# A selective-scan block whose scan tiles change the order of their 128 partitions

## The chip, the core and the metric

The kernel runs on one core of a Trainium2 chip. The metric is the device time of one execution in microseconds, as the median of several runs. The engines are named PE (TensorE, with PEld for its weight loads), DVE (VectorE), ACT (ScalarE), POOL (GpSimd) and SP (SyncE, which here only issues transfers).

## The reference

A batch of 32 sequences of 512 tokens by 256 features goes through one attention layer with a gated feed-forward part, three Mamba layers (l = 0, 1, 2), and a layer of eight experts. What matters here is the state-space scan in each Mamba layer, with D = 256 features and N = 16 states for each:

```
proj = xc @ wx
delta = softplus(proj[..., :D]);  Bi = proj[..., D:D + N];  Ci = proj[..., D + N:]
A = -exp(a_log)
a_bar = exp(delta[..., None] * A)
b_bar = delta[..., None] * Bi[:, :, None, :]
def step(h, inp):                      # over the 512 tokens
    a, bb, xt, ct = inp
    h = a * h + bb * xt[..., None]
    y = sum(h * ct[:, None, :], axis=-1) + dskip * xt
    return (h, y)
```

## The kernel before

**Tiles of the scan.** A (sequence, layer) pair is one phase, so there are 96. Its 256 x 16 feature-state pairs are scanned as 32 tiles of 128 partitions by 512 tokens. A tile holds 32 features (Q = 32) and 4 states. There are two halves of 128 features (h or bh), four blocks of 32 features in a half (b), and four groups of four states (g). Before the change, partition p of a tile is state p // 32 and feature p % 32 of its block: state first, feature last.

**Work of a unit.** A unit (u, or n within its phase, 0 to 15) is a pair of tiles, that is two blocks with the same four states. DVE or POOL makes the drive, state = urep * brow (L1174 on DVE for the four units of OWN, L1388 on POOL for the other twelve). ACT makes the decay, dk = exp(drep * aneg) (L932, with aneg as a scale for each partition). DVE scans (L1181). POOL weighs the result with crow (L1376). PE sums over the four states with the 0/1 matrix sum4 (L684), which maps 128 partitions to 32 features. Five state buffers (NR = 5) go round; a drive waits until PE has summed the unit that held its buffer.

**Transfers.** Four things reach the tiles through memory. drep and urep hold delta and delta*x of one half, spread so that each partition has the row of its feature (all four blocks side by side, 1 MB each). m_put writes delta and the input to du_dram (L589), and m_spread reads them back in four transfers of 256 KB (L604); they are called the puts and the spreads. brow and crow hold the rows of B and C of four states, one row for each partition (256 KB); m_keep writes the 32 rows of a phase to bc_dram (L610), and rows_of describes the source of each row transfer (issued at L574 and L583). A pair of units shares a brow and a crow, each double-buffered, so a phase has eight of each and a row transfer is issued when the pair two before it is done with the buffer. The attention part has transfers of its own: qk_parts is written (L636) and then read back into qst and kst by twelve transfers that write 16 partitions each (L642, L644).

**Order.** All transfers are issued by SP on one queue, in a fixed order, and a wait of SP holds back all that follows. Each engine runs a list of steps written by hand. UNITS gives the offset of each unit's steps, BEGIN, CHAIN and DURING those of a Mamba phase's own steps, EXPERT and PLACE those of the expert layer and of the attention part of another sequence, which are laid between the units. Three phases (one turn) carry one sequence's attention part and one sequence's expert layer, so there are 32 turns with the steady pattern. The first scan starts once the first attention part and its projections are done.

Of the kernel before, what the change touches and what calls it, by code (L numbers as in the profile page):

```python
# [7 lines left out]
ALU = mybir.AluOpType  # L8
ACT = mybir.ActivationFunctionType
AX = mybir.AxisListType  # L10

P = 128
# [5 lines left out]
def layered_block_kernel(nc, x, attn_norm_w, ffn_norm_w, Wq, Wk, Wv, Wo, Wg, Wu, Wd, m_norm_w, Win, conv_w,  # L18
# [8 lines left out]
    B, T, D = x.shape  # L27
# [8 lines left out]
    FT = -(-FF // P)  # L36
    FR = FF - (FT - 1) * P
    NE, _, EH = W1.shape
    ET = NE * EH // P
    G = NS // 2  # L40
# [6 lines left out]
    Q = P // 4  # L47
# [4 lines left out]
    with ctx:  # L52
        def sb(name, shape, dt=F32):
            return ctx.enter_context(nc.sbuf_tensor(name, shape, dt))
# [3 lines left out]
        def sem(name):  # L58
            s = ctx.enter_context(nc.semaphore(name))
            sems.append(s)  # L60
            return s
# [22 lines left out]
        aneg = sb("aneg", [P, NL, NG, NBK])  # L84
        b1c = sb("b1c", [P, ET])

        ident = sb("ident", [P, P])
        identb = sb("identb", [P, P], BF16)
        mean_w = sb("mean_w", [P, P])
        sum4 = sb("sum4", [P, Q])  # L90
# [7 lines left out]
        drep = [sb(f"drep{k}", [P, 4, T]) for k in range(2)]  # L98
        urep = [sb(f"urep{k}", [P, 4, T]) for k in range(2)]
# [46 lines left out]
        bc_dram = nc.dram_tensor("bc_rows", [B * NL, 2 * NS, T], F32).ap()  # L146
        du_dram = nc.dram_tensor("delta_input", [2, 2, HF, P, T], F32).ap()
# [5 lines left out]
        def gate_tile(m):  # L153
# [16 lines left out]
        loads = [  # L170
            (win[:], Win.rearrange("l (h p) n -> p l h n", p=P)),
            (wxd[:], Wx.rearrange("l (h p) n -> p l h n", p=P)),
            (wout[:], Wout.rearrange("l (h p) n -> p l h n", p=P)),
            (wq[:], Wq[0].rearrange("(h p) n -> p h n", p=P)),
            (wk[:, :, 0:P // 2], Wk[0].rearrange("(h p) n -> p h n", p=P)),
            (wk[:, :, P // 2:P], Wk[0].rearrange("(h p) n -> p h n", p=P)),
            (wv[:], Wv[0].rearrange("(h p) n -> p h n", p=P)),
            (wg[:], Wg[0].rearrange("(h p) n -> p h n", p=P)),
# [21 lines left out]

        for l in range(NL):
            for n in range(4):
                loads.append((aneg[n * Q:(n + 1) * Q, l].rearrange("p g b -> p g b"),
                              A_log[l].rearrange("(b d) (g n) -> n d g b", d=Q, n=4)[n]))

        for j in range(4):
# [4 lines left out]
        with nc.Block() as block:  # L211
            @block.sync
            def _(sp):
                for dst, src in loads:
                    with nc.allow_non_contiguous_dma(reason="small columns, once"):
                        sp.dma_start(dst, src).then_inc(s_load, 16)
# [38 lines left out]
            @block.vector  # L255
            def _(dve):
                count = [0]

                def link(ins):
                    count[0] += 1  # L260
                    ins.then_inc(s_dve0, 1)
                    dve.wait_ge(s_dve0, count[0])

                for k in range(3):
                    dve.memset(epsc[:, k:k + 1], (EPS_RMS, EPS_LN, 1.0)[k])
                for e in range(NE):
                    dve.memset(rank_w[:, :, e], float(NE - e))
                dve.memset(dk[:, :, 0:1], 0.0)
                dve.memset(delta_pad[:, :, 0:KC - 1], 0.0)
                dve.memset(vp[:], 1.0)  # L270
                dve.memset(qst[KR:P].bitcast(F32), 0.0)
                link(dve.memset(kst[KR:P].bitcast(F32), 0.0))
                dve.memset(kst[KR:KR + 1, :, :], 1.0)
                dve.wait_ge(s_pool0, 6)
                for e in range(2):
                    dve.tensor_reduce(side[:, e:e + 1], ident[:].rearrange("p (j e i) -> p e j i", e=2, i=HD)[:, e],
                                      AX.XY, ALU.add)

                dve.tensor_reduce(sum4[:], ident[:].rearrange("p (j i) -> p i j", i=Q), AX.X, ALU.add)

                dve.wait_ge(s_load, 16 * len(loads))
                for h in range(HF):
                    for w, c in ((wq, anw), (wk, anw), (wv, anw), (wg, fnw), (wu, fnw)):
                        link(dve.tensor_scalar(w[:, h, :], w[:, h, :], c[:, h:h + 1], None, ALU.mult))
                    for l in range(NL):
                        link(dve.tensor_scalar(win[:, l, h, :], win[:, l, h, :], mnw[:, l, h:h + 1], None,
                                               ALU.mult))
                dve.wait_ge(s_ae, 1)
                dve.tensor_scalar(aneg[:], aneg[:], -1.0, None, ALU.mult)

                dve.wait_ge(s_b1, 1)
                for m in range(ET):
                    for a in range(P // EH):
                        rows = slice(a * EH, (a + 1) * EH)
                        e = m * (P // EH) + a
                        dve.tensor_tensor(b1c[rows, m:m + 1], b1c[rows, m:m + 1],
                                          mb[rows, m * NE + e:m * NE + e + 1], ALU.add)
                for h in range(HF):
                    for e in range(NE):
                        dve.tensor_scalar(w1[:, h, e * EH:(e + 1) * EH], w1[:, h, e * EH:(e + 1) * EH],  # L300
                                          lns[:, h, e:e + 1], None, ALU.mult)
# [32 lines left out]
        d_in = [sem("d_in0"), sem("d_in1")]  # L334
        u_in = [sem("u_in0"), sem("u_in1")]
# [100 lines left out]
        def made(u, own):  # L436

            e, n = divmod(u, NS)
            k = e * len(OWN) + sum(1 for j in OWN if j < n)
            return k if own else u - k  # L440
# [9 lines left out]
        def tiles_of(n):  # L450

            return n // 8, n % 8 // 2, 2 * (n % 2)
# [104 lines left out]
        def sp_program(sp):  # L557

            def rows_of(e, first, n):
                g = tiles_of(n)[1]  # L560
                return bc_dram[e, first + 4 * g:first + 4 * g + 4, :].rearrange(
                    "n (o t) -> n o t", o=1).broadcast_to([4, Q, T])

            def u_rows_b(e, l, n, u, half):
                if half or n % 2:
                    return
                c = u // 2
                if n == 0:
                    sp.wait_ge(m_kept, 16 * (e + 1))
                if c >= 2:  # L570
                    sp.wait_ge(u_driven, made(2 * (c - 1), False))
                    if made(2 * (c - 1), True):
                        sp.wait_ge(u_made, made(2 * (c - 1), True))
                sp.dma_start(brow[c % 2][:], rows_of(e, 0, n)  # L574
                             ).then_inc(b_in[c % 2], 16)

            def u_rows_c(e, l, n, u, half):
                if half or n % 2:
                    return
                c = u // 2  # L580
                if c >= 2:
                    sp.wait_ge(u_weighed, 2 * (c - 1))
                sp.dma_start(crow[c % 2][:], rows_of(e, NS, n)  # L583
                             ).then_inc(c_in[c % 2], 16)
# [7 lines left out]
            def m_spread(i, l, k, h):  # L592
                e = RANK[i, l]
                sp.wait_ge((d_out, u_out)[k][h], 16 * (e + 1))
                if e > 0:
                    last = NS * (e - 1) + 8 * (h + 1)
                    if k == 0:
                        sp.wait_ge(u_decay, HF * last)
                    else:
                        sp.wait_ge(u_driven, made(last, False))  # L600
                        if made(last, True):
                            sp.wait_ge(u_made, made(last, True))
                for j in range(4):
                    sp.dma_start((drep, urep)[k][h][j * Q:(j + 1) * Q], du_dram[e % 2, k, h].rearrange(  # L604
                        "(b p) t -> p b t", p=Q)).then_inc((d_in, u_in)[k][h], 16)

            def m_keep(i, l):
                e = RANK[i, l]
# [816 lines left out]
```

## Time and profile before

| | before |
|---|---|
| median of 3 runs | 9549.7 us (9536.67 to 9552.53) |
| the profiled execution, its own time | 9535.16 us |
| its span, first to last instruction | 9533.3 us |
| PE, DVE, ACT, POOL busy | 77%, 76%, 56%, 68% |
| the queue's packets, as a share of 16 DMA engines' span | 46.9% |
| moved by the queue | 1088.51 MB |
| mean granted clock of TensorE | 0.877 |

The span is that of one profiled execution. Busy shares are averages over the span, so an engine at 76% can still set the pace in one stretch and be idle in another. The DMA share of a stretch is the mean busy share of 16 DMA engines; it can read a little above 1.

### The profile page before, as it was taken

The page shows a single profiled execution, that of the slowest core. Times are in us where ns is not written, and L with a number is a line of the kernel's source. Part 1 is how long each engine was busy: PE and PEld are TensorE (multiplying, and loading weights), DVE is VectorE, ACT ScalarE, POOL GpSimd, SP SyncE. Part 2 cuts the span into 40 slices and gives each one's busy share as a digit, 9 for nine tenths or more (in the row PEclk, how much of TensorE's full clock was granted, in tenths as well). Part 3 has the DMA queues.
Part 4 walks back from the last instruction along what each step waited for, and adds up shares of the span by engine and source line. Part 5 has one row for each costly group of instructions (what it writes and reads, how often), then busy time and mean ns, then how long its engine had stood idle before and what let it go on. Part 6 is the DMA issues. An engine that isn't in the chain of part 4 may idle for free.

```text
span 9533.3 us, 91191 instructions
## 1 busy us (share of the span) xinstructions
PE 7340.5 (77%) x29328; PEld 2724.9 (29%) x29328; DVE 7225.0 (76%) x8477; ACT 5376.3 (56%) x8387; POOL 6463.2 (68%) x2701
## 2 busy tenths in 40 slices
PE   5677788777778777788777788877788877788854
PEld 2222233222223222333222233322232322233311
DVE  2477887877878777878777778777878777778774
ACT  2455566555566565566565566565556565556542
POOL 0376676766777766777766677766677766677684
PEclk8788899888899888899888899888889888889876
DMA  2345544545554444454445454445554444554441
GB/s 51 72 118 123 120 122 116 124 110 122 122 125 118 119 113 119 120 127 117 117 117 121 118 128 117 116 118 120 122 123 115 116 119 119 122 123 121 110 121 53
DMA packets 664080, 1094.34 MB, mean 115 GB/s; under 512 B 73816, under 2 KB 208656, under 8 KB 663568
## 3 DMA queue, kind: packets, MB, share of 16 engines
q1 hardware_dynamic: 663600, 1088.51, 46.9%
q8 instruction: 232, 3.80, 0.2%
q14 instruction: 248, 2.03, 0.1%
HBM read 909.53 MB, written 178.78 MB: 114 GB/s over the span
## 4 chain that ended last, share of the span: by engine, by line
DMA 23%; issue 20%; POOL 19%; PE 18%; DVE 10%; SPq 6%; ACT 4%; POOLq 0%; DVEq 0%; ACTq 0%
POOL state L1376 11%; DMA crow<-bc_rows 11%; POOL state L1388 8%; DMA brow<-bc_rows 8%; PE mb L662 6%; SPq L604 4%; PE hb L662 3%; DVE state L1181 3%; PE hb L771 2%; DMA delta_input<-delta_pad 2%; DMA qk_parts<-parts 2%; DVE parts L1303 2%; DVE state L1174 1%; PE hb L667 1%; PE yb L684 1%
## 5 line engine op out<-in xcount | busy, mean ns | idle before, releaser
L1376 POOL TENSOR_TENSOR state<-state,crow 128x1024 f32<-128x1024 f32 x1536 | 3705.0, 2420 | 1076.7 <-DVE state L1181 814.2
L1181 DVE TENSOR_TENSOR_SCAN state<-dk,state 128x512 f32<-128x512 f32 x3072 | 3656.1, 1212 | 677.3 <-POOL state L1388 332.2
L1388 POOL TENSOR_TENSOR state<-urep,brow 128x1024 f32<-128x1024 f32 x1152 | 2819.4, 2448 | 1933.2 <-DMA brow<-bc_rows 1317.3
L932 ACT ACTIVATE dk<-drep,aneg 128x511 f32<-128x511 f32 x3072 | 2084.8, 686 | 1680.6 <-DVE state L1181 1667.4
L684 PE MATMUL yb<-state,sum 128*32 128x512 f32 x6144 | 927.4, 679 | 434.2 <-POOL state L1376 434.2
L827 PE MATMUL hb<-kst,qst 96*128 96x128 bf16 (+3 forms) x2048 | 609.6, 362 | 650.4 <-DMA kst<-qk_parts 403.0
L1303 DVE TENSOR_REDUCE parts<-hb 128x1 f32<-128x128 f32 (+3 forms) x2048 | 843.4, 479 | 318.3 <-PE hb L829 315.4
L662 PE MATMUL mb<-xn,win 128*128 128x512 f32 x1536 | 845.7, 678 | 63.7 <-DVE xn L1202 45.5
L662 PE MATMUL mb<-xc,wxd 128*128 128x512 f32 (+1 forms) x1152 | 690.2, 731 | 264.7 <-DVE delta_pad L1219 161.7
L1108 ACT ACTIVATE prob<-hb 128x512 f32<-128x512 f32 (+1 forms) x1408 | 716.4, 559 | 82.7 <-PE hb L850 67.0
L1174 DVE TENSOR_TENSOR state<-urep,brow 128x1024 f32<-128x1024 f32 x384 | 648.2, 1688 | 0.0
L848 PE MATMUL hb<-qst,kst 128*128 128x512 bf16 (+3 forms) x2048 | 528.9, 307 | 117.5 <-ACT prob L1108 98.5
L662 PE MATMUL mb<-sz,wout 128*128 128x512 f32 x768 | 465.3, 737 | 125.0 <-DVE resid L1195 95.8
L956 ACT ACTIVATE delta_pad<-mb 128x512 f32<-128x512 f32 x192 | 114.8, 598 | 745.4 <-PE mb L662 742.6
L1211 DVE SCALAR_TENSOR_TENSOR mb<-delta_pad,cw,mb 128x512 f32<-128x512 f32 x576 | 433.2, 752 | 133.7 <-ACT mb L972 120.0
L827 PEld LDWEIGHTS hb<-kst,qst 96*128 96x128 bf16 x2048 | 216.1, 109 | 1085.5 <-DVE parts L1303 563.4
L829 PE MATMUL hb<-identb,maskk 128*128 128x128 bf16 x2048 | 510.9, 254 | 0.0
L662 PEld LDWEIGHTS mb<-xn,win 128*128 128x128 f32 x1536 | 293.6, 211 | 462.4 <-issue 322.8
L684 PEld LDWEIGHTS yb<-state,sum 128*32 128x32 f32 x6144 | 127.3, 114 | 999.7 <-POOL state L1376 686.3
L863 PE MATMUL hb<-prob,vp 128*32 128x512 f32 (+3 forms) x4096 | 382.8, 445 | 18.2 <-ACT parts L1117 17.6
L850 PE MATMUL hb<-maskk,identb 128*128 128x128 bf16 x2048 | 391.1, 220 | 0.0
L662 PE MATMUL hb<-hxn,wg 128*128 128x512 f32 (+1 forms) x768 | 371.5, 622 | 21.9 <-DVE hxn L1342 21.9
(161 smaller groups left out, 9677.1 us busy)
## 6 DMA issues: line engine op xcount, KB each, us to landing
drep<-delta_input SPq DMA_DIRECT2D x768, 256.0 KB, 5.5
urep<-delta_input SPq DMA_DIRECT2D x768, 256.0 KB, 8.3
brow<-bc_rows SPq DMA_DIRECT2D x768, 256.0 KB
crow<-bc_rows SPq DMA_DIRECT2D x768, 256.0 KB
qst<-qk_parts SPq DMA_DIRECT2D x192, 256.0 KB, 9.3
delta_input<-delta_pad SPq DMA_DIRECT2D x192, 256.0 KB, 5.0
delta_input<-mA SPq DMA_DIRECT2D x192, 256.0 KB, 4.0
qk_parts<-parts SPq DMA_DIRECT2D x32, 1152.0 KB, 8.7
```

What stands on the lines that cost most here:

```text
L662: last = pe.matmul(dst, w[:, h, cols:cols + n], src[:, h, :], start=(h == 0), stop=(h == HF - 1))
L684: last = pe.matmul(yb[k * Q:(k + 1) * Q, bh, :], sum4[:], state[(u - 1 + k // 2) % NR][:, k % 2, :], start=False, stop=(g == NG - 1))
L827: pe.matmul(hb[:, b, col:col + n], qst[0:KR, h, c * P:n], kst[0:KR, h // 4, 0:n], start=True, stop=False)
L829: last = pe.matmul(hb[:, b, col + n - P:col + n], maskk[:], identb[:], start=False, stop=True)
L848: pe.matmul(hb[:, w % 2, k * n:(k + 1) * n], kst[:, a, c * P:(c + 1) * P], qst[:, 4 * a + head, c * P:T], start=True, stop=False)
L932: act.activation(dk[:, half, 1:T], drep[bh][:, b + half, 1:T], ACT.Exp, scale=aneg[:, l, g, k:k + 1]).then_inc(u_decay, 1)
L1108: act.activation(v[:, heads[0] * n:(heads[-1] + 1) * n], hb[:, w % 2, 0:len(heads) * n], ACT.Exp, scale=SCALE).then_inc(h_p, 1)
L1174: dve.tensor_tensor(state[u % NR][:], urep[bh][:, b:b + 2, :], over_halves(brow[c % 2][:]), ALU.mult).then_inc(u_made, 1)
L1181: dve.tensor_tensor_scan(v, dk[:, half, :], v, 0.0, ALU.mult, ALU.add).then_inc(u_scanned, 1)
L1303: last = dve.tensor_reduce(mx[:, c, h:h + 1], hb[:, b, col:col + (c + 1) * P], AX.X, ALU.max)
L1376: pool.tensor_tensor(v[:], v[:], over_halves(crow[c % 2][:]), ALU.mult).then_inc(u_weighed, 1)
L1388: pool.tensor_tensor(state[u % NR][:], urep[bh][:, b:b + 2, :], over_halves(brow[c % 2][:]), ALU.mult).then_inc(u_driven, 1)
```

## The change

The partitions of a scan tile are put in the other order: partition p becomes feature p // 4 of the block and state p % 4. Four places follow. The loads of aneg go to every fourth partition. sum4 is built with the other index inside. A row transfer's source is now "four adjacent rows, and that 32 times", with the 32 repeats outermost. A spread's four transfers are cut by block and not by state: each writes one block into all 128 partitions, every source row four times in succession. The number of transfers and their bytes are as before, and so are the waits and the order of work.

```
-                loads.append((aneg[n * Q:(n + 1) * Q, l].rearrange("p g b -> p g b"),
+                loads.append((aneg[n:P:4, l].rearrange("p g b -> p g b"),
                               A_log[l].rearrange("(b d) (g n) -> n d g b", d=Q, n=4)[n]))
...
-                dve.tensor_reduce(sum4[:], ident[:].rearrange("p (j i) -> p i j", i=Q), AX.X, ALU.add)
+                dve.tensor_reduce(sum4[:], ident[:].rearrange("p (i j) -> p i j", i=Q), AX.X, ALU.add)
...
             def rows_of(e, first, n):
                 g = tiles_of(n)[1]
-                return bc_dram[e, first + 4 * g:first + 4 * g + 4, :].rearrange(
-                    "n (o t) -> n o t", o=1).broadcast_to([4, Q, T])
+                return bc_dram[e:e + 1, first + 4 * g:first + 4 * g + 4, :].broadcast_to([Q, 4, T])
...
-                for j in range(4):
-                    sp.dma_start((drep, urep)[k][h][j * Q:(j + 1) * Q], du_dram[e % 2, k, h].rearrange(
-                        "(b p) t -> p b t", p=Q)).then_inc((d_in, u_in)[k][h], 16)
+                for b in range(4):
+                    sp.dma_start((drep, urep)[k][h][:, b, :], du_dram[e % 2, k, h, b * Q:(b + 1) * Q, :].rearrange(
+                        "d (o t) -> d o t", o=1).broadcast_to([Q, 4, T])).then_inc((d_in, u_in)[k][h], 16)
```

## Rows read from the trace of the kernel before

**Rows 1.** The page: span, busy engines, and the chain that ended last.

```profile
span 9533.3 us, 91191 instructions
...
PE 7340.5 (77%) x29328; PEld 2724.9 (29%) x29328; DVE 7225.0 (76%) x8477; ACT 5376.3 (56%) x8387; POOL 6463.2 (68%) x2701
...
DMA 23%; issue 20%; POOL 19%; PE 18%; DVE 10%; SPq 6%; ACT 4%; POOLq 0%; DVEq 0%; ACTq 0%
POOL state L1376 11%; DMA crow<-bc_rows 11%; POOL state L1388 8%; DMA brow<-bc_rows 8%; PE mb L662 6%; SPq L604 4%; PE hb L662 3%; DVE state L1181 3%; PE hb L771 2%; DMA delta_input<-delta_pad 2%; DMA qk_parts<-parts 2%; DVE parts L1303 2%; DVE state L1174 1%; PE hb L667 1%; PE yb L684 1%
```

**Rows 2.** POOL's waits: who waited for whom, us in total, times, longest.

```profile
POOL state L1388 <- DMA brow<-bc_rows: 1317.3, 210, 286.6
POOL state L1376 <- DVE state L1181: 814.2, 333, 7.8
POOL state L1388 <- PE yb L684: 615.6, 198, 6.5
POOL state L1376 <- DMA crow<-bc_rows: 261.7, 169, 6.2
```

**Rows 3.** Busy time in stretches; last: clock, DMA share, GB/s. Rows; spreads; q, k; weights.

```profile
4973.00:4977.00 4.00, 3.34 (x8) 1.44 (x8) 3.93 (x5) 3.72 (x5) 3.75 (x3) 1.00 0.26 100
4804.50:4810.50 6.00, 2.71 (x12) 0.56 (x11) 4.99 (x5) 4.48 (x8) 6.00 (x4) 0.89 1.06 216
4842.00:4854.00 12.00, 2.47 (x12) 0.68 (x4) 6.41 (x6) 3.35 (x6) 4.65 (x2) 0.70 1.15 115
12.00:17.00 5.00, 0.00 (x0) 0.00 (x0) 0.00 (x0) 0.00 (x0) 0.00 (x0) 1.00 1.07 369
```

**Rows 4.** The page: the queue's share, and the put of delta with us to landing.

```profile
q1 hardware_dynamic: 663600, 1088.51, 46.9%
...
delta_input<-delta_pad SPq DMA_DIRECT2D x192, 256.0 KB, 5.0
```

**Rows 5.** SP's timeline: start, us, instruction, count; set-up, and one phase.

```profile
29.73 9.18 SPq L216 DMA_DIRECT2D aneg<-in_L_attn_A_log_dram  x12
...
4801.87 1.75 SPq L604 DMA_DIRECT2D drep<-delta_input  x4
...
4805.62 0.53 SPq L574 DMA_DIRECT2D brow<-bc_rows  x1
```

**Rows 6.** SP's timeline behind the q and k transfers.

```profile
4840.85 0.53 SPq L574 DMA_DIRECT2D brow<-bc_rows  x1
...
4846.09 11.00 SPq L604 DMA_DIRECT2D urep<-delta_input  x4
...
4858.84 5.24 SPq L583 DMA_DIRECT2D crow<-bc_rows  x1
```

**Rows 7.** POOL's timeline; in brackets the idle time before, and its releaser.

```profile
4806.96 4.68 POOL L1376 TENSOR_TENSOR state<-state,crow 128x1024 f32<-128x1024 f32 x2
4816.18 2.34 POOL L1388 TENSOR_TENSOR state<-urep,brow 128x1024 f32<-128x1024 f32 x1 [4.54 <-DMA brow<-bc_rows]
...
4861.14 2.34 POOL L1388 TENSOR_TENSOR state<-urep,brow 128x1024 f32<-128x1024 f32 x1 [13.82 <-DMA brow<-bc_rows]
4868.67 4.65 POOL L1376 TENSOR_TENSOR state<-state,crow 128x1024 f32<-128x1024 f32 x2 [5.19 <-DMA crow<-bc_rows]
4875.64 2.35 POOL L1388 TENSOR_TENSOR state<-urep,brow 128x1024 f32<-128x1024 f32 x1 [2.32 <-DMA brow<-bc_rows]
```

**Rows 8.** The chain of waits in order of time: start, us, what.

```profile
4795.27 6.58 DMA delta_input<-delta_pad
```

**Rows 9.** SP's own waits, as in rows 2.

```profile
SPq L604 <- DMA delta_input<-delta_pad: 250.0, 96, 5.5
```

**Rows 10.** Busy time by phase, one turn: PE, PEld, DVE, ACT, POOL, then clock, DMA share, GB/s.

```profile
4828.00:4942.00 114.00, 84.49 (x464) 33.42 (x464) 82.84 (x123) 58.04 (x101) 67.77 (x29) 0.81 0.53 113
4942.00:5023.00 81.00, 72.62 (x243) 25.58 (x242) 70.08 (x71) 54.54 (x83) 66.73 (x29) 0.98 0.43 116
5023.00:5115.00 92.00, 71.47 (x212) 26.42 (x210) 72.53 (x73) 55.40 (x80) 67.15 (x28) 0.88 0.46 125
```

## The prediction, made before the changed kernel was run

> **What bounds the kernel now.** I read the page from the top: busy shares, then the chain of waits. No engine is full: PE is busy 77% of the span, DVE 76%, GpSimd 68% [rows 1]. The chain says why: 23% of it is DMA, 11% the rows of C (crow) and 8% the rows of B (brow), and 4% more is SyncE's own time at L604, where the spreads are issued [rows 1]. Then I asked who waits. GpSimd's drive (L1388) waits for brow for 1317.3 us; 286.6 us of that is the one wait before the first scan, so 1030.7 us are steady. Its weighing (L1376) waits for crow for 261.7 us. Together 1292 us, 40.4 us in each of the 32 turns of three phases [rows 2]. A phase takes (9533.3 - 286.6) / 96 = 96.3 us. So the kernel is bound, in places, by when rows land, and the question is why 256 KB takes so long.
>
> The DMA columns over short stretches answer that. **Rows alone** (only row transfers under way): share 0.26 at 100 GB/s [rows 3]. 0.26 of 16 engines is 4.2 busy engines, 24 GB/s each: a row transfer runs on four engines, and its 256 KB take 262144 / 100 GB/s = 2.6 us. **Spreads alone**: share 1.06, so all 16, but only 216 GB/s, 13.5 an engine; each of these transfers writes 32 partitions. **The q and k parts**, which write 16 partitions: 1.15 and 115 GB/s. **The weight loads** at the start, mostly written over 128 partitions: 1.07 and 369 GB/s, 23 an engine [rows 3]. So there are two separate defects: row transfers use a quarter of the engines at full rate, and spreads use all engines at half rate. All are issued on one queue, so a row stands behind the spreads, and other transfers behind four overloaded engines.
>
> **The change, part by part.**
> *Aneg and sum4.* Twelve small loads and one reduction before the first scan, of the same sizes with another stride. The twelve loads take SyncE 9.18 us in all [rows 5]; I cost the change at nothing, with 3 us to either side as the bound. The matmuls on sum4, scans, decays, drives and weighings keep shapes and counts: nothing.
>
> *Row transfers (1536).* The source was four rows outermost, each repeated 32 times; it becomes 32 repeats outermost, of four adjacent rows. Issue takes SyncE 0.53 us now [rows 5]; the spreads' form takes 0.44 (4 in 1.75), so issue may change by 0.1 us a transfer, and SyncE is mostly waiting: nothing. Data time: if 32 outermost spreads over 16 engines, 262144 / 369 GB/s = 0.7 us instead of 2.6. Bounds: 0.7 by the weight loads, 2.6 if the engine count stays four; I take 0.7, since transfers with 32 outermost (the spreads) do show all 16 engines busy [rows 3].
> The Trainium skill (DMA: Bandwidth & Descriptors, Why a DMA increments its semaphore by 16 and not by 1) says that the engine count is the largest number up to 16 that divides the outermost sizes of both sides: 4 before, 16 after. The share of 0.26 agrees with the 4; no row here shows the 16 for this pattern. By the rule the term is 0.7 us, without it it could be 2.6.
>
> *Spreads (384 of four transfers each).* Each transfer wrote four blocks of 32 partitions; now it writes one block of all 128, each source row four times in succession. Same number, bytes and issues. The 1 MB takes 1048576 / 216 GB/s = 4.9 us now, and 2.8 at the weight loads' 369. Bounds 2.8 and 4.9; I take 2.9, because the rate in [rows 3] goes with the number of partitions written (115, 216 and 369 for 16, 32 and 128).
>
> *Where that lies on the path.* First place, once a turn: the q and k transfers fill the queue, and behind them stand brow, a delta spread, crow, an input spread, the next brow and the next crow (the first brow, the input spread and the last crow are shown) [rows 6]. GpSimd waits 13.82, 5.19 and 2.32 us there, 21.3 in all [rows 7]. From the first drive (4861.14) to the next (4875.64) is 14.5 us, and the data between them is 4.9 + 2.6 + 4.9 + 2.6 = 15.0: the stretch is the queue's. After: 2.9 + 0.7 + 2.9 + 0.7 = 7.2, about what GpSimd needs there anyway (2.34 + 4.65 = 7.0). That is 7.3 us gained, and 1.9 by the shorter first brow: 9.2 a turn, 294 us over 32. What stays is the q and k data itself, some 12 us of the first wait. PE is busy 2.47 of 12 us there and DVE 6.41 [rows 3], so nearly all of it reaches the end; I take 0.9: 265 us.
>
> Second place, in every phase: two spreads issued from 4801.87 on, then brow at 4805.62 [rows 5], which GpSimd uses at 4816.18 after idling 4.54 us [rows 7]. 4.9 + 4.9 + 2.6 = 12.4 us of data reach back to 4803.8, 2 us after the first issue. After: 2.9 + 2.9 + 0.7 = 6.5 us, landing at 4810.3, before GpSimd is free at 4811.64. Such waits are the remaining 40.4 - 21.3 = 19.1 us a turn; I leave 2.1 for small gaps, so 17 us, 544 us in all. Here the other engines are not idle: DVE is busy 4.99 of 6 us and PE 2.71 [rows 3]; and with GpSimd earlier, the next releasers in its list take over, the scan (814.2 us) and the sum that frees a state buffer (615.6 us) [rows 2]. I convert 0.55: 300 us.
>
> Third: the put of delta waits behind the four overloaded engines (6.58 us in the chain [rows 8] against a median of 5.0 [rows 4]). SyncE waits 250.0 us for it at 96 spreads [rows 9]; a tenth of that on the path, 25 us.
>
> Sum: 265 + 300 + 25 = 590 off the profiled execution's 9535.2 (span 9533.3 and 1.9 around it), which gives 8945. The median of the runs is 9549.7, 0.15% above it; I say 8950.
>
> The conversions can't be read from a row. Their bounds are 0.4 and 1.0 of the 838 us gross: 335 to 838 us. At 8680 a phase would take (8680 - 287) / 96 = 87.4 us, with GpSimd busy 67 in each and DVE 70 to 83 [rows 10]: within reach, and little below it is.
>
> **The rivals.**
> *Only the rows get faster.* The spreads keep 216 GB/s, for instance because engines that serve neighbouring partitions collide. Then the first place gives four rows by 1.9 = 7.6 us a turn, and three other waits 2 us each: 13.6 by 32 by 0.65 = 283 us: 9250. 
> *The transfers are faster, and the order of work absorbs it.* DVE and PE at 70 and 73 us of an 81 us phase [rows 10] hold the pace in the middle phase already; then only half of the first place shows, 130 us: 9405.
> *The change doesn't do it.* The engine count stays four and the spreads keep their rate: 9540.
> *Slower: sixteen engines read the same 8 KB.* If that place of the memory gives no more than so much, a row transfer occupies all 16 engines, not four, while it lasts, and everything queues behind it. A phase holds 16 rows. The rest is 0.469 by 96.3 us [rows 4] = 45, less the rows' 16 by 2.6 by 0.26 = 11, less what the four spreads save, 8: 26 us. It decides from about 4 us a row (65 GB/s): 64 + 26 = 90 of the 96 us. At 4.5 us I get 9900. For it: no row has more than four engines on one place. Against: those four draw 24 GB/s each, as much as the weight loads' engines.
>
> **How the numbers follow.** The forecast 0.58, only the rows 0.17, absorbed 0.12, no effect 0.05, slower 0.08. The predicted time is the likeliest, 8950, its own range 8700 to 9150. The range for all, 8680 to 9400, leaves out no effect, the slower case and most of the absorbed one. Runs of this kernel (9536.7 to 9552.5) agree to about 0.2%, so that is the bound of "same". Faster 0.58 + 0.17 + 0.12 = 0.87, same 0.05, slower 0.08.
>
> **What would show it.** Right: row transfers show as bursts of 0.7 us with a share near 1; a stretch of spreads shows 350 GB/s or so; brow leaves the head of GpSimd's waits, and what is left of it sits once a turn behind the q and k parts; the queue's share falls from 46.9% [rows 4] to about 40% at unchanged bytes. Wrong: spreads at 216 GB/s (first rival); GpSimd's waits for scan and sum grow by what brow's lose (second); rows at 0.26 (third); all 16 engines busy for microseconds at under 100 GB/s (fourth).

## The result, and the profile after

The changed kernel takes 9315.7 us (median of 4 runs, 9300.99 to 9318.75) against 9546.2 before (four runs of it, beside these); the ratio is 0.9756, with a 95% interval of 0.9739 to 0.9773. It is 2.4% faster. 6.2% was forecast.

The transfers did what was forecast. The changed kernel in stretches (busy time by engine; last: clock, DMA share, GB/s): one row transfer (the brow issued at 4716.88), spreads alone, a spread that had stood behind the q and k parts, the q and k parts, and then the three phases of a turn.

```profile
4718.30:4718.80 0.50, 0.50 (x2) 0.26 (x1) 0.50 (x1) 0.50 (x1) 0.50 (x1) 0.50 0.98 369
4702.00:4706.00 4.00, 1.84 (x4) 0.51 (x3) 2.12 (x2) 1.32 (x2) 4.00 (x2) 0.98 0.95 316
4754.00:4757.00 3.00, 3.00 (x16) 1.34 (x14) 2.53 (x7) 0.00 (x0) 2.34 (x1) 0.50 1.05 389
4741.00:4753.00 12.00, 3.02 (x13) 0.83 (x12) 7.18 (x7) 4.08 (x7) 4.67 (x2) 0.73 1.15 113
4730.00:4839.00 109.00, 84.30 (x468) 32.72 (x471) 83.54 (x124) 58.72 (x103) 67.21 (x29) 0.81 0.48 118
4839.00:4918.00 79.00, 71.87 (x240) 25.16 (x232) 69.12 (x68) 53.40 (x82) 67.86 (x29) 0.98 0.38 121
4918.00:5013.00 95.00, 74.09 (x213) 28.14 (x214) 75.47 (x74) 55.14 (x80) 68.18 (x28) 0.87 0.36 120
```

Against [rows 3], a row transfer went from share 0.26 and 100 GB/s to 0.98 and 369 GB/s (0.7 us of data for 2.6), and spreads from 216 to 316 GB/s, and to 389 behind the q and k parts. The q and k parts stayed at 113 to 115. Against [rows 10], the three phases of this turn went from 114, 81 and 92 us to 109, 79 and 95. One turn is not the rule. Over all 32 turns, with a phase counted from its first weighing to the first of the next, and POOL's waits for brow and crow in it (us, sums of 32 phases):

| phase of a turn | length before | after | waits for rows before | after |
|---|---|---|---|---|
| first, with the q and k parts | 3528 | 3349 | 739 | 264 |
| second | 2660 | 2591 | 200 | 83 |
| third | 2986 | 3007 | 353 | 57 |

The first phases lost 475 us of waits and became 179 us shorter, the second 116 and 69. The third lost 297 us of waits and became 21 us longer.

The page of the changed kernel, busy engines, the queue's share, the chain, and us to landing:

```profile
PE 7267.6 (78%) x29328; PEld 2735.5 (29%) x29328; DVE 7350.5 (79%) x8477; ACT 5370.4 (58%) x8387; POOL 6501.0 (70%) x2701
...
q1 hardware_dynamic: 682032, 1088.58, 40.1%
...
PE 31%; DVE 28%; issue 13%; ACT 11%; DMA 7%; POOL 6%; SPq 2%; POOLq 0%; DVEq 0%; ACTq 0%
DVE state L1180 9%; PE hb L661 9%; PE mb L661 8%; DVE parts L1302 6%; DMA kst<-qk_parts 5%; ACT prob L1107 4%; DVE state L1173 4%; POOL state L1375 3%; POOL state L1387 3%; PE hb L862 3%; DVE mb L1210 2%; PE yb L683 2%; PE hb L847 2%; DMA qk_parts<-parts 2%; PE hb L826 2%
...
brow<-bc_rows SPq DMA_DIRECT2D x768, 256.0 KB, 3.0
crow<-bc_rows SPq DMA_DIRECT2D x768, 256.0 KB, 3.1
...
delta_input<-delta_pad SPq DMA_DIRECT2D x192, 256.0 KB, 2.0
```

DMA and POOL were 42% of the chain and are 13%; PE, DVE and ACT were 32% and are 70% [rows 1]. The chain has left the scan's transfers and runs through the engines' own work. (Line numbers are one lower than before.) POOL's waits in the changed kernel (us in total, times, longest):

```profile
POOL state L1375 <- DVE state L1180: 1009.1, 342, 8.5
POOL state L1387 <- PE yb L683: 952.2, 310, 6.5
POOL state L1387 <- DMA brow<-bc_rows: 662.8, 36, 290.4
POOL state L1387 <- issue: 93.5, 31, 3.1
POOL state L1375 <- DMA crow<-bc_rows: 34.2, 31, 1.7
```

Without the first wait for brow, the waits for rows went from 1292 us [rows 2] to 662.8 - 290.4 + 34.2 = 407, so 886 us went, a little more than the 838 forecast. But the wait for the scan rose by 195, that for PE's sum by 337, "issue" by 94, and POOL's own busy time by 38: 663 us in all. 886 - 663 = 223, and the span fell by 220. (POOL's busy time and its waits fill the span, so the two must agree; what is measured is how little is left.) **A quarter reached the end.**

One instance of how it was given back stands at the prediction's own second place. POOL and PE in the changed kernel there:

```profile
4713.36 2.37 POOL L1387 TENSOR_TENSOR state<-urep,brow 128x1024 f32<-128x1024 f32 x1
4715.67 3.34 POOL L1375 TENSOR_TENSOR state<-state,crow 128x1024 f32<-128x1024 f32 x1
4722.98 2.34 POOL L1387 TENSOR_TENSOR state<-urep,brow 128x1024 f32<-128x1024 f32 x1 [3.97 <-PE yb L683]
```

```profile
4713.79 6.37 PE L661 MATMUL hb<-hxn,wq 128*128 128x512 f32 x8 [4.57 <-DVE hxn L1288]
4719.99 1.88 PE L661 MATMUL hb<-hxn,wk 128*128 128x512 f32 x4
4721.81 1.07 PE L683 MATMUL yb<-state,sum 128*32 128x512 f32 x8
```

The same stretch of the kernel before, PE and then the drive that follows the one of [rows 7] at 4816.18:

```profile
4811.78 5.80 PE L662 MATMUL hb<-hxn,wq 128*128 128x512 f32 x8 [4.57 <-DVE hxn L1289]
...
4819.23 1.06 PE L684 MATMUL yb<-state,sum 128*32 128x512 f32 x8
```

```profile
4821.24 2.34 POOL L1388 TENSOR_TENSOR state<-urep,brow 128x1024 f32<-128x1024 f32 x1
```

Count from the q projection's start on PE, which waits for DVE's hxn for 4.57 us in both. The drive that waited for brow starts at +4.40 before and at -0.43 after: 4.8 us ahead. The next drive starts at +9.46 before and +9.19 after: 0.3 us ahead. It needs a state buffer. PE sums units in pairs, and the pair that frees this buffer stands in PE's list behind the q and k projections, at +7.45 before and +8.02 after. Here the wait for brow lay over the wait for the sum and hid it. Not every place is like this one, as the part on the prediction shows.

### The profile page after: what moved, and what is told of

The parts are those of the page before. It is cut to its first block, busy times and chain, and to the rows that moved or that the text cites. A ratio compares the mean times of both kernels' runs of the same rounds, so it can differ in the third digit from the quotient of the medians.

```text
span 9313.7 us, 91191 instructions
## 1 busy us (share of the span) xinstructions
PE 7267.6 (78%) x29328; PEld 2735.5 (29%) x29328; DVE 7350.5 (79%) x8477; ACT 5370.4 (58%) x8387; POOL 6501.0 (70%) x2701
## 3 DMA queue, kind: packets, MB, share of 16 engines
q1 hardware_dynamic: 682032, 1088.58, 40.1%
## 4 chain that ended last, share of the span: by engine, by line
PE 31%; DVE 28%; issue 13%; ACT 11%; DMA 7%; POOL 6%; SPq 2%; POOLq 0%; DVEq 0%; ACTq 0%
DVE state L1180 9%; PE hb L661 9%; PE mb L661 8%; DVE parts L1302 6%; DMA kst<-qk_parts 5%; ACT prob L1107 4%; DVE state L1173 4%; POOL state L1375 3%; POOL state L1387 3%; PE hb L862 3%; DVE mb L1210 2%; PE yb L683 2%; PE hb L847 2%; DMA qk_parts<-parts 2%; PE hb L826 2%
## 5 line engine op out<-in xcount | busy, mean ns | idle before, releaser
L1375 POOL TENSOR_TENSOR state<-state,crow 128x1024 f32<-128x1024 f32 x1536 | 3768.4, 2460 | 1046.6 <-DVE state L1180 1009.1
L826 PE MATMUL hb<-kst,qst 96*128 96x128 bf16 (+3 forms) x2048 | 604.9, 361 | 524.9 <-DMA kst<-qk_parts 337.4
L661 PE MATMUL mb<-xc,wxd 128*128 128x512 f32 (+1 forms) x1152 | 660.9, 703 | 265.3 <-DVE delta_pad L1218 155.2
L1173 DVE TENSOR_TENSOR state<-urep,brow 128x1024 f32<-128x1024 f32 x384 | 674.7, 1757 | 0.0
L661 PE MATMUL mb<-sz,wout 128*128 128x512 f32 x768 | 438.1, 699 | 142.0 <-DVE resid L1194 96.3
L847 PEld LDWEIGHTS hb<-qst,kst 128*128 128x128 bf16 x2048 | 194.9, 97 | 667.0 <-ACT prob L1107 514.3
```

What stands on the lines that cost most here:

```text
L661: last = pe.matmul(dst, w[:, h, cols:cols + n], src[:, h, :], start=(h == 0), stop=(h == HF - 1))
L826: pe.matmul(hb[:, b, col:col + n], qst[0:KR, h, c * P:n], kst[0:KR, h // 4, 0:n], start=True, stop=False)
L847: pe.matmul(hb[:, w % 2, k * n:(k + 1) * n], kst[:, a, c * P:(c + 1) * P], qst[:, 4 * a + head, c * P:T], start=True, stop=False)
L1173: dve.tensor_tensor(state[u % NR][:], urep[bh][:, b:b + 2, :], over_halves(brow[c % 2][:]), ALU.mult).then_inc(u_made, 1)
L1375: pool.tensor_tensor(v[:], v[:], over_halves(crow[c % 2][:]), ALU.mult).then_inc(u_weighed, 1)
```

## The experiments

All ratios are to the kernel before, each run beside it on the same chip, with 95% intervals of 0.001 to 0.003 to either side.

**Each half alone.** The new source of the row transfers on the kernel before:

```
-                return bc_dram[e, first + 4 * g:first + 4 * g + 4, :].rearrange(
-                    "n (o t) -> n o t", o=1).broadcast_to([4, Q, T])
+                return bc_dram[e:e + 1, first + 4 * g:first + 4 * g + 4, :].broadcast_to([Q, 4, T])
```

> The kernel before, with the new source of the row transfers alone (four adjacent rows, that 32 times); spreads, aneg and sum4 stay in the old order, so B and C rows meet the wrong states and the output is not the reference's; no time depends on it. Theory (the gain is given back at the sums): every wait that shortens ends at the next wait for PE's sum, so the two halves of the change do not add; rows alone give a ratio to before of about 0.985. Rival (what is left is still transfers): the ratio is half of the change's or better, 0.985 to 0.98, and the other half adds the rest. Decisive is the sum of this run's and the next one's gain against the change's 2.44%.

And the new m_spread on the kernel before (the spreads' lines of the diff, nothing else):

> The kernel before, with the new spreads alone; row transfers, aneg and sum4 stay in the old order, so the output is not the reference's. Theory: spreads at twice the rate remove most of the waits behind them, ratio about 0.983; the two gains add to more than 2.44%, since one alone already uncovers the wait for the sum. Rival: 0.99, and the gains add up to 2.44% at most.

Measured: rows alone 0.9784, spreads alone 0.9895. The gains are 2.16% and 1.05%, together 3.21%, more than the change's 2.44%: they overlap, as the theory had it, though it had the split wrong. The rows' source is nearly the whole change (0.9784 against 0.9756). Spreads alone leave POOL's wait for brow at 996.3 us, rows alone at 715.2.

**Hardly any data.** From the second phase on, every row transfer and spread moves 16 rows of 2 KB:

```
+                if e > 0:
+                    return bc_dram[e, first + 4 * g:first + 4 * g + 1, :].broadcast_to([16, T])
...
+                few = P if e == 0 else 16
+                sp.dma_start(brow[c % 2][0:few], rows_of(e, 0, n)
...
+                    if e > 0:
+                        sp.dma_start((drep, urep)[k][h][0:16, b, :], du_dram[e % 2, k, h, b * Q:b * Q + 16, :]
```

> The changed kernel, where from the second phase on each row transfer and each of the four transfers of a spread writes only 16 partitions (16 rows of 2 KB, one for each DMA engine), with the rest of each tile left as it was, so the output is not the reference's. The number of transfers, waits and engine instructions stays. Theory: the tile transfers hardly bind any more, so this gives at most 0.5% over the changed kernel: ratio to before 0.970 to 0.976. Rival (the missing gain is still in the transfers' data): another 2 to 4%, ratio 0.94 to 0.955.

Measured: 0.9781, a little above the 0.970 to 0.976 of the theory, and a span of 9313.1 us against the changed kernel's 9313.7. The queue's share, and what is left of POOL's wait for brow:

```profile
q1 hardware_dynamic: 341552, 391.28, 19.0%
```

```profile
POOL state L1395 <- DMA brow<-bc_rows: 632.4, 36, 280.2
```

The share fell from 40.1% to 19.0% and nothing came of it. The data of the scan's transfers bind nowhere after the change; the 366 us between the forecast and the result are not in them. The 352 us of waits for brow past the first one (632.4 - 280.2) remain with hardly any data in the rows: the q and k parts, which stand ahead in the queue, are unchanged in this run.

**Six state buffers.**

```
-        NR = 5
+        NR = 6
...
-        wu = sb("wu", [P, HF, FF])
+        wu = wg
```

> The changed kernel with six state buffers in place of five; to make room for the sixth, the up projection uses the gate projection's weights and its own are not loaded (same matmuls, other output). Theory (the gain is given back at the sum that frees a state buffer): GpSimd's wait for PE's sum, 952 us after the change, falls to under 400 us, and the ratio to before falls from 0.976 to about 0.955. Rival (the lists of PE and DVE themselves are what is full, GpSimd only waits elsewhere): the wait moves to the scan and the ratio stays within 0.5% of 0.976.

Measured: 0.9923, so 1.7% slower than the changed kernel. POOL's waits of this run:

```profile
POOL state L1374 <- DVE state L1179: 1803.0, 664, 10.2
...
POOL state L1386 <- PE yb L682: 123.1, 90, 3.0
```

The wait for the sum went as expected (952 to 123), and the wait for the scan took all of it and more (1009 to 1803). Neither account had it slower. DVE's busy time rose from 7350.5 to 7764.9 us, 348 us of it in its own drives, whose mean went from 1757 to 2665 ns. One of them, on DVE and beside it on POOL:

```profile
4749.26 3.28 DVE L1172 TENSOR_TENSOR state<-urep,brow 128x1024 f32<-128x1024 f32 x1
```

```profile
4749.10 2.36 POOL L1386 TENSOR_TENSOR state<-urep,brow 128x1024 f32<-128x1024 f32 x1
```

The DVE instruction ends at 4752.54, 1.1 us after POOL's at 4751.46, and its shortest instance takes 1.194 us: it seems to run only when POOL's has ended. The Trainium skill (SBUF — State Buffer, Who interferes with whom) says so: a VectorE instruction with two inputs in SBUF shares a read port with a GpSimd instruction that reads SBUF, and the later one waits for the whole of it. These two rows agree.

**Less other work.** Cuts on the kernel before and on the changed one alike: DVE's maxima, PE's feed-forward matmuls, both.

```
-                        last = dve.tensor_reduce(mx[:, c, h:h + 1], hb[:, b, col:col + (c + 1) * P], AX.X, ALU.max)
+                        last = dve.tensor_reduce(mx[:, c, h:h + 1], hb[:, b, col:col + 32], AX.X, ALU.max)
...
-                project(hb[0:n, m % 3, :], wg, hxn, m * P, n).then_inc(h_g, 1)
+                project(hb[0:n, m % 3, 0:P], wg, hxn[:, :, 0:P], m * P, n).then_inc(h_g, 1)
...
-                                   ACT.Exp, scale=SCALE).then_inc(h_p, 1)
+                                   ACT.Exp, scale=SCALE / 256).then_inc(h_p, 1)
```

Both cuts:

> The kernel before with less work beside the scan: the attention's maxima are taken over 32 columns in place of 128 to 512 (DVE), and the gate, up and down matmuls run on 128 of 512 tokens (PE); the exponent's scale is lowered so that nothing overflows. Output is not the reference's; the scan and all transfers stay. It is the base for the next run. Theory (after the change the lists of DVE and PE set the pace, before it the transfers do a good part of it): 3% faster than before, ratio 0.97. Rival (POOL's own work and the port it shares with DVE set the pace): under 1%.

> The changed kernel with the same work left out as in the run before. Theory: with room in the lists of DVE and PE more of the 886 us of shorter waits reaches the end, so the change is worth more here than 2.4%: at least 4% from the run before to this one, ratio to before about 0.925. Rival: the change is worth 2 to 3% again, ratio about 0.95.

DVE's alone:

> The kernel before with only DVE's work cut: the attention's maxima over 32 columns (exponent's scale lowered so that nothing overflows; output not the reference's). DVE's busy time falls by some 440 us. Both theories: little, ratio 0.99 to 1.0. Base for the next run.

> The changed kernel with only that cut. Theory A (DVE's list took the gain, above all in the phase with the maxima): the change is worth 3.5% or more here, ratio to before about 0.955. Theory B (PE's list took it, since the sums stand behind matmuls of the feed-forward part): 2.4 to 2.8%, ratio about 0.97.

PE's alone:

> The kernel before with only PE's work cut: gate, up and down matmuls on 128 of 512 tokens (output not the reference's). PE's busy time falls by some 600 us. Both theories: little, ratio 0.99 to 1.0. Base for the next run.

> The changed kernel with only that cut. Theory A (DVE's list): 2.4 to 2.8% between the two, ratio about 0.97. Theory B (PE's list): 3.5% or more, ratio about 0.955. If both cuts give part of it, the two lists share the loss.

| other work | kernel before | changed | worth of the change |
|---|---|---|---|
| all of it | 1 | 0.9756 | 2.4%, 230 us |
| DVE's cut | 0.9796 | 0.9536 | 2.7%, 249 us |
| PE's cut | 1.0062 | 0.9721 | 3.4%, 325 us |
| both cut | 0.9874 | 0.9457 | 4.2%, 402 us |

The worth is one minus the quotient of the two ratios, good to about 0.2 points. With the same transfers and the same scan, the change is worth 75% more once both engines have less else to do. That is the theory of these runs, and the rival (POOL and the port set the pace, worth the same 2 to 3%) falls. With PE's cut alone the worth rises by 95 us; it stays just under the 3.5% that was written for PE's list. With DVE's cut alone it rises by 19 us, which the intervals do not tell from nothing. Both together give 172.

Two things weaken this. The bases moved more than was expected: DVE's cut alone made the kernel before 2.0% faster where at most 1% was written, and with PE's cut added it was 1.3% where 3% was written. And the mean granted clock moved too: in the profiled executions the change takes it from 0.877 to 0.884 with all work, from 0.877 to 0.892 with DVE's cut, from 0.832 to 0.845 with PE's and from 0.835 to 0.854 with both. So a part of the larger worth can be the clock's; no run separates it. With both cut, the change takes 945 us off POOL's waits for rows and 414 off the span, 44% where it was a quarter. POOL still waits 889.5 us for the sum, so the amount of PE's and DVE's other work is not the whole of the loss.

**The q and k parts.** The same idea at the place that the change left alone: product n goes to partitions n, n + 6, n + 12 and so on.

```
-                    rows = slice(n * HD, (n + 1) * HD)
+                    rows = slice(n, KR, len(PRODUCTS))
```

> The changed kernel with the same idea applied to the q and k parts: product n goes to every sixth of the 96 partitions, starting at n, in place of 16 neighbours (both operands alike, so the sum over 96 partitions and the output stay). Theory (a transfer's rate goes with how widely its partitions lie): the twelve transfers run at 200 to 360 GB/s in place of 115, PE's wait for kst falls from 337 us to about 100, the rest of the brow wait (372 us past the first) nearly goes, and, as all engines stand still there, nearly all of it counts: ratio to before 0.945 to 0.955. Rival (also this gain is absorbed, or 16 scattered partitions are no faster): 0.97 or more.

> The kernel before with the q and k parts on every sixth partition, the rest unchanged. Theory: the same place is relieved, but the spreads and rows behind it still take 15 us: ratio 0.97 to 0.98. With the run before it shows whether the two changes add: if the q and k transfers are an own term, the change's 2.4% and this run's gain add up to the run before.

Measured: 0.9473 (0.9459 to 0.9487) on the changed kernel and 0.9742 on the kernel before. The product of the two single changes is 0.9742 x 0.9756 = 0.9504, so they add, with 0.3% to spare. The stretch with q and k under way in the first of these runs:

```profile
4598.00:4604.00 6.00, 5.95 (x19) 2.27 (x20) 5.96 (x6) 3.42 (x6) 3.53 (x2) 1.00 1.06 226
```

226 GB/s in place of 115, PE's wait for kst at 99.9 us in place of 337.4 (100 was written), and DMA at 2% of the chain. Here the gain was not absorbed: 3% of the time for one line. PE had been idle for 9.5 of the 12 us and DVE for 5.6 [rows 3]. Of POOL's wait for brow past the first, 372 us before this edit, 140 are left, where "nearly goes" was written. This is the fastest version that ran, 9042.9 us.

**Changes of the order.** All on the changed kernel or on the run with the q and k parts spread.

```
-        OWN = (4, 7, 12, 15)
+        OWN = (4, 12)
```

> The changed kernel with six state buffers (up projection again on the gate's weights, its own not loaded) and with two in place of four drives of a phase on DVE, units 4 and 12. With four, six buffers gave a ratio of 0.992, DVE's drives rose from 1757 to 2665 ns in the mean and DVE's busy time by 414 us. Theory (six buffers cost by collisions: DVE's drives have two inputs in SBUF and wait for GpSimd's instruction to end): half the drives on DVE, half the collisions, DVE's busy time falls by some 500 us and the ratio goes to 0.975 or below. Rival (GpSimd is the one that is full, at 71%): 192 more drives of 2.4 us on GpSimd make it slower than 0.992.

> The changed kernel with five buffers and two drives of a phase on DVE, units 4 and 12, in place of four. Theory (collisions): DVE's busy time falls by 337 us (192 drives of 1757 ns) or more, GpSimd's rises by 460; since DVE's list is near the pace, 0 to 1.5% faster than the changed kernel, ratio 0.962 to 0.976. Rival (GpSimd's list has no room, since two units more of it stand ahead of each weighing): slower than the changed kernel, ratio 0.98 to 1.0.

Measured: 0.9912 with six buffers (0.9923 with four own) and 0.995 with five, where 0.962 to 0.976 was the theory's. DVE's busy time fell by 448 and 468 us, and the time stayed in the one and rose by 2% in the other. So collisions are seen in the rows, but halving the drives on DVE did not win back what six buffers cost. The run also put 192 more drives on POOL (its busy time went from 6685 to 6979 us), so the two can't be told apart, and what made six buffers slow is left open. With five buffers the time fell into the rival's range, and POOL and "issue" are 74% of the chain: POOL's list has no room for two more drives ahead of its weighings.

```
-                step(dve.tensor_copy(lg[:], hb[:, 2, 0:NC * NE].rearrange("p (c e) -> p c e", c=NC)))
+                lg = hb[:, 2, 0:NC * NE].rearrange("p (c e) -> p c e", c=NC)
...
-        UNITS = {"b": -10, "drive": -13, "decay": -4, "scan": -3, "c": -5, "weigh": -9, "sum": 4}
+        UNITS = {"b": -10, "drive": -13, "decay": -4, "scan": -3, "c": -5, "weigh": -9, "sum": 2}
```

> The run with the q and k parts spread (ratio 0.9473), where the expert choice works on the logits in PSUM in place of a copy in SBUF, so that its small DVE instructions have at most one input in SBUF. Theory (the lock): the 32 comparisons that take 2017 ns each for 32 elements a partition fall to about 300, some 60 us of DVE's busy time go, which stand on the expert layer's chain once a turn: ratio 0.940 to 0.944. Rival (absorbed again): within 0.2% of 0.9473.

> The run before this one, with PE's sums one slot (two positions, half a pair) earlier in its list, which frees state buffers earlier. Theory (the sum that frees a buffer stands behind matmuls of the other parts in PE's list, which is where the change's gain was given back): GpSimd's wait for PE's sum falls from 940 us to under 600, ratio 0.5 to 2% below the run before. Rival (as with six buffers, the wait moves to the scan, and PE now stands waiting for GpSimd at the sums): same or up to 2% slower.

Measured: 0.9476 for the choice in PSUM, the same as without it, though the comparisons went from 2016 to 199 ns, none above 200, and DVE's busy time fell by 63 us. And 1.0799 with the sums earlier, 14% slower. POOL's waits of the latter:

```profile
POOL state L1375 <- DVE state L1180: 3048.2, 812, 12.6
...
POOL state L1387 <- PE yb L683: 116.6, 80, 2.7
```

The wait for the sum falls from 945 to 117 us, and that for the scan triples. PE then stands at sums that aren't ready: its matmuls there wait 778 us for POOL's weighing where they waited 341. That what stands behind them comes late for DVE fits this, and wasn't traced. The wait for the sum can't be moved away by itself.

## Why the prediction was wrong

*The reading of what bounds the kernel* held for the places and not for their weight. Rows on four engines (share 0.26), spreads at half rate (216 GB/s), one queue: all three show as written.

*The row transfers' term* was right: 0.7 us forecast, 369 GB/s measured; the fourth rival (16 engines on the same 8 KB) and the third are out. The Trainium skill (DMA: Bandwidth & Descriptors, Why a DMA increments its semaphore by 16 and not by 1) gives 16 engines when 32 stand outermost on one side and 128 on the other; the share of 0.98 agrees.

*The spreads' term* was right in kind: 2.9 us for 1 MB forecast. Behind the q and k parts it is 1048576 / 389 GB/s = 2.7 us, at the second place 1048576 / 316 GB/s = 3.3; why the two differ is open. The first rival (spreads keep their rate) is out, though its 9250 lies nearest to the result, by accident. Its ground was that engines collide where, by the Trainium skill (SBUF — State Buffer, Door 1: The DMA port swizzle), partitions 0 to 3 and 32 to 35 share one port; a stretch at 389 GB/s, above the 369 of the weight loads, shows no such cost here. A spread's transfer costs SyncE 0.6 us an issue and not 0.44:

```profile
4698.66 2.46 SPq L603 DMA_DIRECT2D drep<-delta_input  x4
```

That was taken as nothing. SyncE's share of the chain went from 6 to 2%, so it does not show in the time.

*The gross gain* was right: 838 us forecast, 886 measured.

*Scans, drives and weighings* were costed at nothing, as their shapes and counts stay. But DVE's busy time rose by 125 us and POOL's by 38. Two DVE instructions that came to lie beside POOL's make up most of DVE's part, 56 and 51 us (last section). Taking the 51 away again gained nothing, by the run with the choice in PSUM.

***The step that failed is the conversion***, from waits that go to time that goes. It took 0.9 at the first place, 0.55 at the second, and bounds of 0.4 and 1.0 for both; 220 of 886 is 0.25, outside the bounds. By phase (the table in the section on the result): the second place lies in every phase, so the first phases were booked at 265 + 100 = 365 us; they gave 179, though 475 us of waits went there. The other two phases were booked at 200 us together and gave 48, out of 413; in the third phases all of it was absorbed. What is left at the first place is the q and k data, as the prediction said, and that term alone was worth another 3%.

I had the releasers' list in front of me and wrote that "the next releasers in its list take over", but set a number for it from how idle DVE and PE were in 6 us. Two things in the trace of the kernel before were not read. One is when the buffer of the next drive becomes free. The sums at 4819.23 ended at 4820.29, and the next drive stood at 4821.24. However early brow came, that drive could gain 0.95 us, not 4.54. This is no rule, though. Of POOL's 177 waits for brow of over 1 us past the first, only 17 are followed by a drive of POOL's whose buffer came free less than 1 us before it; the median is some 4 us. If each drive behind such a wait could gain no more than that, the 1010 us of these waits would still be worth 646. So this bound was not enough to give the 0.25. The other is where the chain runs in each phase. In the third phases it ran through PE for 1232 of 2986 us already before the change, in the first and second for 216 of 3528 and 106 of 2660. That the phases whose chain was partly PE's gained nothing fits this; no run tests it. Which instruction took each microsecond back in the others is not shown.

The second rival (the order absorbs it), given 0.12 and 9405 us, describes what happened best; the time fell between it and the forecast, and inside the range.

*The third term*, 25 us for the puts, can't be told apart, though its cause held: the put of delta lands after 2.0 us in the median in place of 5.0 [rows 4], and SyncE's wait for it fell from 250.0 us [rows 9] to 62.6.

## What to carry to other kernels

A removed wait is not worth its length. Two readings of the trace say more: when the conditions of the following instruction were met, and whether the chain of that phase runs through the waiting engine at all. Neither gave the price here: the first alone would have left 646 us, where 220 came. A wait over which PE mostly stands still (the q and k parts: PE busy a fifth of the stretch) paid in full: in that run POOL's waits for rows past the first fell by 232 us and the time by 273. In the rhythm of a hand-written order, a wait paid what the neighbouring waits left. And read the DMA share beside the GB/s: here share 0.26 at 24 GB/s an engine was a source cut into too few pieces, and share 1 at half that rate a destination too narrow in partitions, and both were mended in an access pattern.

## What the runs showed of the hardware

Destinations of 16 neighbouring partitions took 113 to 115 GB/s, of 32 neighbouring 216, of 16 at every sixth place 226, of 128 316 to 389, with shares of 0.95 to 1.15. So how widely the partitions lie matters, and not their number alone: 16 spread out ran twice as fast as 16 neighbours.

DVE's instruction on 32 elements a partition with both inputs in SBUF (lg, L1246 before) took 422 ns in the mean before the change and 2016 after it, 191 or 193 at its shortest; with one input moved to PSUM it took 199 or 200 in all 32 instances. The sum of two 128x1024 tiles in SBUF (resid and hxn) went from 1548 to 3309. The sum of the same size with one input in PSUM (resid and hb) took 1214 and 1209. That the former two had come to lie beside POOL's instructions fits these numbers; the two rows of the run with six buffers show one such pair.

With PE's feed-forward work cut, the kernel before became 0.6% slower, not faster, and its mean granted clock fell from 0.877 to 0.832 (0.884 to 0.845 on the changed kernel, which became 0.4% faster by 0.9721 to 0.9756). Some of PE's other matmuls took longer there, the sums 722 ns for 679 and those on wout 828 for 737 in the mean, others did not (those on win, 673 for 678). That the clock is the whole reason wasn't tried.
